# Later row loads, an earlier routing, and weight products laid apart in a four-stage kernel

## The chip, the cores and the metric

One core of a Trainium2 chip runs the whole program. The metric is the device time of one execution in microseconds (us); a run's number is the median over its executions. All data are float32 except where three bfloat16 parts of a tensor are multiplied in place of it.

## The reference

The input is 32 batches of 256 rows of 128 numbers. Four layers follow one another, each reading the layer norm of its input and adding its result to it:

```
x = x + linear_attention(layernorm(x))   # 16 heads, 128 features a head, elu + 1
x = x + experts(layernorm(x))            # top 1 of 8, hidden 512, gelu
x = x + retention(layernorm(x))          # 8 heads, decay mask, gated output
x = x + experts(layernorm(x))            # the same weights again
```

An expert layer takes for every row the expert with the largest gate and computes `score * (gelu(x @ w1[e] + b1[e]) @ w2[e] + b2[e])`.

## The kernel before

**Rows and tiles.** The 8192 rows are 64 tiles of 128 rows, kept in SBUF in `row`, with mean, root, score and token number beside the 128 values. A batch is two tiles.

**Attention.** The five engines run 32 batches, pipelined; an engine's program for a batch is `body(b, p)`, cut into 16 units `s` by an order written out by hand. In each unit TensorE makes one product of the features (`feature`, lines 702 and 705); the rest hangs on numbered units: `values` (line 688) at unit 12 makes v of batch b + 2, ScalarE's `copy_v` (line 860) at unit 13 takes it out, `kv_transposes` (line 727) at unit 13 needs ScalarE's `copy_kvT` of unit 12 and feeds VectorE's `copy_kv` (line 973). Batches 22 to 29 (`ROUTE_AT + 4` on) also make, one expert a batch, the products of `w2` with the gate's matrix (line 793, all four at unit 9), which ScalarE copies at unit 10.

**Routing.** A tile's rows go to their expert by an indirect DMA that GpSimd issues, one for each tile (`Route.scatter`, line 291), to the DRAM tensor `xdisp`. A layer's tiles are routed in two parts, so that the first is done while the layer before still runs: 32 and 32 tiles for the first expert layer, 24 and 40 for the second. The second part is routed by VectorE inside the expert layer (`logits`, `choose`, `scores`, `take_counts`, `running`, `places`, `block_map`), with TensorE's `counts` and ScalarE's `exponentials` between; GpSimd then scatters its tiles, and the block loads of part two (from `SPLIT` on, block 39 or 31) wait for them.

**Expert layers.** 78 blocks of 128 rows (`NBLK`), each of one expert. For block j SyncE loads the rows (line 1103) up to eight blocks ahead (`XB`; it waits for `y_sb` of block j - 8), ScalarE loads the expert's weights (line 1198), VectorE normalises (line 1232), TensorE transposes (line 1132), multiplies into the hidden layer (line 1140) and, two blocks later, out of it (line 1150); VectorE adds bias and residual, and GpSimd scatters the block's result (line 1118, `finished(j)`): to `xres` in DRAM in the first layer, to the output in the second. GpSimd starts with these only when it has scattered part two.

**The first expert layer and the start of retention.** While the first expert layer ends, each engine also does early pieces of retention, hung on the number of blocks left (`early(left)`, called after the block j = 78 - left in that engine's own loop). SyncE waits until blocks 0 to 38 are home in `xres` (`rows_home`, line 1322) and reads four groups of eight tiles back into `row` (`load_rows`, line 1328); GpSimd turns their statistics into roots (`row_root`, lines 1455 to 1466); VectorE normalises batches 0 to 2, TensorE projects 0 and 1, VectorE turns them, and `high` (ScalarE), `rest_of` and `weigh` (GpSimd), `middle` (ScalarE) and `low` (GpSimd) split the result in three bfloat16 parts. After the last block SyncE's `main` stores and restacks the parts of batch 0 (`stack`, lines 1401 and 1406), waits with `rows_home` for the remaining blocks, reads two more groups and only then goes on to batch 1, whose scores (line 1585) wait for it. The retention bodies follow, 32 of them.

**Cuts.** The scatters into `xres` count on one semaphore for each range of blocks between `cuts`. The ring of 42 result buffers is used again from block 42 on: VectorE then waits once for each whole range (`finish`).

## Time and profile before

| | us |
|---|---|
| median of 3 runs (lowest, highest) | 1368.19 (1364.23, 1372.37) |
| the profiled execution | 1365.57 |
| its span, first to last instruction | 1363.8 |
| TensorE matmul busy | 1136.5 |
| VectorE busy | 1035.8 |
| ScalarE busy | 891.0 |
| GpSimd busy | 811.1 |
| mean granted TensorE clock | 0.943 of full speed |

The span is what the sums below are made against. PE is TensorE, PEld its weight loads, DVE VectorE, ACT ScalarE, POOL GpSimd, SP SyncE; `SPq` is the moment at which SyncE issues a DMA. A share of busy time is a mean over four stages with different limits, so the stages are read one by one. In a row of the timeline the bracket at the end is the time for which the engine stood idle before it, and what released it.

### The profile page before, as it was taken

The page shows a single profiled execution, that of the slowest core. Times are in us where ns is not written, and L with a number is a line of the kernel's source. Part 1 is how long each engine was busy: PE and PEld are TensorE (multiplying, and loading weights), DVE is VectorE, ACT ScalarE, POOL GpSimd, SP SyncE. Part 2 cuts the span into 40 slices and gives each one's busy share as a digit, 9 for nine tenths or more (in the row PEclk, how much of TensorE's full clock was granted, in tenths as well). Part 3 has the DMA queues.
Part 4 walks back from the last instruction along what each step waited for, and adds up shares of the span by engine and source line. Part 5 has one row for each costly group of instructions (what it writes and reads, how often), then busy time and mean ns, then how long its engine had stood idle before and what let it go on. Part 6 is the DMA issues. An engine that isn't in the chain of part 4 may idle for free.

```text
span 1363.8 us, 36087 instructions
## 1 busy us (share of the span) xinstructions
PE 1136.5 (83%) x10747; PEld 863.6 (63%) x10747; DVE 1035.8 (76%) x2745; ACT 891.0 (65%) x2091; POOL 811.1 (59%) x1161
## 2 busy tenths in 40 slices
PE   2877777777777888878996978999999998786997
PEld 2444444444444555447996866777777776686996
DVE  1999999999999989886674756778788675463664
ACT  2999999999968989865553443554545444343553
POOL 6444545454536666302777546788877887457775
PEclk8899999999979999789998998999989898798998
DMA  4998743334434324614767555334334343254663
GB/s 100 230 224 242 173 69 69 69 69 69 70 48 88 81 64 87 134 38 156 233 223 218 170 150 145 111 111 121 113 105 113 111 113 97 91 185 160 215 222 123
DMA packets 183511, 177.58 MB, mean 130 GB/s; under 512 B 24940, under 2 KB 150153, under 8 KB 182993
## 3 DMA queue, kind: packets, MB, share of 16 engines
q1 hardware_dynamic: 151680, 116.37, 35.5%
q10 hardware_dynamic: 22608, 41.29, 8.7%
q0 software_dynamic: 9088, 18.25, 4.5%
q8 instruction: 69, 1.13, 0.4%
q14 instruction: 66, 0.53, 0.1%
HBM read 79.69 MB, written 56.84 MB: 100 GB/s over the span
## 4 chain that ended last, share of the span: by engine, by line
PE 42%; issue 14%; POOL 13%; ACT 12%; DVE 10%; DMA 3%; SPq 2%; DVEq 1%; ACTq 1%; POOLq 0%
PE bank L1140 10%; PE bank L1150 9%; ACT a_ex L884 6%; POOL xdisp L291 3%; ACT a_neg L877 3%; DVE a_qphi L966 3%; PE bank L702 3%; PE bank L1552 2%; PE bank L740 2%; PE bank L1653 2%; POOL r_fac L1486 2%; PE bank L1132 1%; PE bank L1604 1%; DVE a_kphi L966 1%; PE bank L1628 1%
## 5 line engine op out<-in xcount | busy, mean ns | idle before, releaser
L884 ACT ACTIVATE a_ex<-a_neg 128x512 f32<-128x512 f32 x512 | 306.2, 629 | 2.2 <-DVE a_neg L952 2.1
L1189 ACT ACTIVATE f_hT<-bank,wc 128x128 f32<-128x128 f32 x624 | 177.8, 368 | 166.0 <-PE bank L1140 144.7
L877 ACT ACTIVATE a_neg<-bank 128x512 f32<-128x512 f32 x288 | 172.8, 600 | 55.3 <-PE bank L702 42.4
L602 POOL TENSOR_TENSOR a_rest<-a_qk,a_parts 128x512 f32<-128x512 f32 x32 | 37.2, 1161 | 239.3 <-ACT a_parts L853 239.3
L1140 PE MATMUL bank<-f_xT,wc 128*128 128x128 f32 x1248 | 172.5, 283 | 7.1 <-DMA wc<-w1b 2.2
L966 DVE SCALAR_TENSOR_TENSOR a_kphi<-bank,a_ex 128x512 f32<-128x512 f32 x256 | 169.1, 681 | 8.2 <-ACT a_ex L884 5.5
L966 DVE SCALAR_TENSOR_TENSOR a_qphi<-bank,a_ex 128x512 f32<-128x512 f32 x256 | 171.3, 680 | 2.0 <-ACT a_ex L884 1.9
L291 POOL DMA_INDIRECT xdisp<-row,posi x128 | 126.1, 985 | 78.0 <-DVE posi L375 42.3
L1150 PE MATMUL bank<-w2s,f_hT 128*128 x1248 | 171.7, 281 | 0.7 <-issue 0.4
L952 DVE TENSOR_SCALAR a_neg<-bank 128x512 f32<-128x512 f32 x224 | 153.0, 683 | 25.0 <-PE bank L702 20.3
L702 PE MATMUL bank<-a_pstk,a_stk 96*128 96x256 bf16 x512 | 100.7, 292 | 81.1 <-DVE a_qphi L966 48.5
L1140 PEld LDWEIGHTS bank<-f_xT,wc 128*128 128x128 f32 x1248 | 158.7, 199 | 10.1 <-issue 7.1
L1150 PEld LDWEIGHTS bank<-w2s,f_hT 128*128 128x128 f32 x1248 | 155.1, 192 | 2.6 <-issue 1.7
L1244 DVE TENSOR_TENSOR yb<-bank,b2bc 128x136 f32<-128x136 f32 (+1 forms) x156 | 46.1, 295 | 115.7 <-PE bank L1150 110.5
L702 PEld LDWEIGHTS bank<-a_pstk,a_stk 96*128 96x128 bf16 x512 | 39.6, 101 | 132.5 <-DVE a_qphi L966 50.4
L1486 POOL TENSOR_TENSOR r_fac<-r_ms,mhalf 128x16 f32<-128x16 f32 x32 | 93.5, 2920 | 29.1 <-DVE r_ms L1878 29.0
L705 PE MATMUL bank<-a_stk,a_pstk 96*128 96x256 bf16 x512 | 93.2, 278 | 10.5 <-DVE a_qphi L966 8.7
L1118 POOL DMA_INDIRECT xres<-yo,oi x78 | 77.1, 988 | 37.0 <-DVE yo L1261 19.3
L1118 POOL DMA_INDIRECT out<-yo,oi x78 | 76.9, 986 | 26.2 <-issue 21.1
L740 PE MATMUL bank<-a_qphi,a_kvS 128*32 128x256 f32 x1024 | 87.1, 416 | 0.0
L1738 ACT COPY r_v<-bank 128x512 f32<-128x512 f32 x32 | 18.7, 586 | 102.3 <-PE bank L1572 102.3
L717 PE MATMUL bank<-a_kphi,a_v 128*32 128x128 f32 x2048 | 83.7, 283 | 0.0
(210 smaller groups left out, 2610.4 us busy)
## 6 DMA issues: line engine op xcount, KB each, us to landing
wc<-w1b ACTq DMA_DIRECT2D x156, 258.0 KB
a_stk<-a_bounce SPq DMA_DIRECT2D x192, 128.0 KB, 4.6
r_stk<-r_bounce SPq DMA_DIRECT2D x384, 64.0 KB
a_bounce<-a_parts SPq DMA_DIRECT2D x32, 384.0 KB, 2.3
r_bounce<-r_parts SPq DMA_DIRECT2D x96, 128.0 KB, 2.3
xdisp<-zrow SPq DMA_DIRECT2D x26, 429.0 KB, 7.9
xb<-xdisp SPq DMA_DIRECT2D x156, 71.5 KB
row<-xres SPq DMA_DIRECT2D x8, 568.0 KB, 4.9
```

What stands on the lines that cost most here:

```text
L291: pool.indirect_dma_start(self.moe["xdisp"][self.layer], bass.IndirectOffsetOnAxis(ap=self.moe["posi"][:, i:i + 1], axis=0), self.buf["row ...
L702: last = nc.tensor.matmul(dst, stk[:, p, pair, 1, t * P:(t + 1) * P], pstk[:, 2 * pair:2 * pair + 2, :], start=True, stop=True)
L740: last = nc.tensor.matmul(AT_BANK[CT * r:CT * (r + 1), g * 256:(g + 1) * 256], kvS[:, 4 * k + r, :], qphi[:, 2 * k + r // 2, r % 2 * 256:( ...
L877: nc.scalar.activation(neg[:, s % 4, :], RING[s % 4][:], ACT.Relu, scale=-1.0).then_inc(neg_act, 1)
L884: nc.scalar.activation(ex[:, s % 4, :], neg[:, s % 4, :], ACT.Exp, scale=-1.0 if s % 2 == 0 or s == 9 else 1.0).then_inc(expd, 1)
L952: nc.vector.tensor_scalar_min(neg[:, s % 4, :], RING[s % 4][:], 0.0).then_inc(neg_dve, 1)
L966: nc.vector.scalar_tensor_tensor(dst, RING[s % 4][:], 0.0, ex[:, s % 4, :], ALU.max, ALU.add).then_inc(phi, 1)
L1118: pool.indirect_dma_start(back["rows"], bass.IndirectOffsetOnAxis(ap=oi[:, at:at + 1], axis=0), yo[:, at, :], None, bounds_check=NT * P - ...
L1140: last = nc.tensor.matmul(h_bank[j % 2][:, k * P:(k + 1) * P], wc[:, j % WB, k * P:(k + 1) * P], xT[:, j % 3, :], start=True, stop=True)
L1150: last = nc.tensor.matmul(y_bank[j % 2][:, None, 0:width], hT[:, j % HB, k * P:(k + 1) * P], moe["w2s"][:, ds(e * HC + k, 1), 0:width], st ...
L1189: nc.scalar.activation(hT[:, j % HB, k * P:(k + 1) * P], h_bank[j % 2][:, k * P:(k + 1) * P], ACT.Gelu, bias=wc[:, j % WB, HID + k:HID + k ...
L1486: nc.gpsimd.tensor_tensor(fac[:], ms[:], buf["mhalf"][:, 0:TPB * RH], ALU.pow).then_inc(root, 1)
```

## The change

In attention the four weight products of a batch stand at units 9 (one), 10 (two) and 11 (one), their copy at unit 12; `values` moves from unit 12 to 13 and `copy_v` from 13 to 14, for every batch. In the first expert layer the scatters into `xres` get a third cut, and the early pieces of retention other numbers of blocks left: most later, GpSimd's `row_root(0)` earlier, batch 1's `middle` in `main`. In the second expert layer the steps of part two's routing stand at blocks 2, 3, 3, 3, 4 and 6 in place of 3, 4, 5, 6, 7 and 9; the first one keeps its own.

```diff
-        back = dict(rows=xres, cuts=(20, 39), out=[... for i in range(3)], ...)
+        back = dict(rows=xres, cuts=(10, 20, 39), out=[... for i in range(4)], ...)
 # attention, TensorE
-                    if s == 9 and known(b) and ROUTE_AT + 4 <= b < ROUTE_AT + 4 + E:
+                    if s in (9, 10, 11) and known(b) and ROUTE_AT + 4 <= b < ROUTE_AT + 4 + E:
                         e = b - ROUTE_AT - 4
-                        pe.wait_ge(at_sb, 2 * b)
-                        pe.wait_ge(bulk["w"], BULK_W)
-                        for k in range(HC):
+                        if s == 9:
+                            pe.wait_ge(at_sb, 2 * b)
+                            pe.wait_ge(bulk["w"], BULK_W)
+                        for k in ((0,), (1, 2), (3,))[s - 9]:
                             last = nc.tensor.matmul(LINEAR[:, k * E:(k + 1) * E], ...)
-                        last.then_inc(mix_ps, 1)
+                        if s == 11:
+                            last.then_inc(mix_ps, 1)
-                    if s == 12 and holds(b, 2):
+                    if s == 13 and holds(b, 2):
                         values(b + 2)
 # attention, ScalarE
-                    if s == 10 and known(b) and ROUTE_AT + 4 <= b < ROUTE_AT + 4 + E:
+                    if s == 12 and known(b) and ROUTE_AT + 4 <= b < ROUTE_AT + 4 + E:
                         nc.scalar.copy(moe["w2s"]...)
-                    if s == 13 and holds(b, 2):
+                    if s == 14 and holds(b, 2):
                         copy_v(b + 2, p)
 # experts: exponentials at STEPS[0], counts at STEPS[2], routing(i) at STEPS[0..5]
+    STEPS = (3, 4, 5, 6, 7, 9) if const else (2, 3, 3, 3, 4, 6)
 # retention, SyncE early
-            if left == 25:
+            if left == 15:
                 rows_home(sp, before, back, 0)
-            if left in (25, 23, 21, 19):
-                g = (25 - left) // 2
-                load_rows(sp, buf, back, g, min(g, 1))
+            if 12 <= left <= 15:
+                load_rows(sp, buf, back, 15 - left, min(15 - left, 1))
```

The other early pieces, by blocks left, before and after:

| engine | piece | before | after |
|---|---|---|---|
| GpSimd | `row_root(0)` | 28 | 32 |
| GpSimd | `rest_of(0)`, `weigh(0)` / `low(0)` | 15 / 13 | 16 / 14 |
| GpSimd | `rest_of(1)`, `weigh(1)` / `low(1)` | 7 / 5 | 5 / 1 |
| VectorE | `normalised(0)` / `(1)` / `(2)` | 21 / 17 / 12 | 17 / 14 / 8 |
| VectorE | `turn(0, 0)` / `turn(0, 1)`, `rotate(0)` | 16 / 14 | 13 / 11 |
| VectorE | `turn(1, 0)` / `turn(1, 1)`, `rotate(1)` | 11 / 9 | 7 / 5 |
| TensorE | `norm_transposes(0)` / `(1)` / `(2)` | 18 / 13 / 6 | 15 / 9 / 4 |
| TensorE | `project(0, ...)`, two halves | 16, 14 | 13, 11 |
| TensorE | `project(1, ...)`, two halves | 11, 9 | 8, 5 |
| ScalarE | `copy_xnT(0)` / `(1)` | 18 / 13 | 15 / 9 |
| ScalarE | `high(0)` / `middle(0)` | 12 / 10 | 9 / 8 |
| ScalarE | `high(1)` / `middle(1)` | 4 / 2 | 3 / in `main` |

## Rows read from the trace of the kernel before

**Rows 1.** Windows by stage: PE, PEld, DVE, ACT, POOL busy, clock, DMA share, GB/s

```profile
612.00:803.00 191.00, 168.62 (x1362) 163.14 (x1363) 120.67 (x509) 97.78 (x326) 120.01 (x131) 0.96 0.63 196
```

**Rows 2.** Chain that ended last, first expert layer: start, us, what

```profile
729.59 2.13 DMA xres<-yo,oi
...
737.82 1.71 PE bank L1140 x8
...
753.35 0.89 PE bank L1140 x8
```

**Rows 3.** Timeline of TensorE at the gap

```profile
737.34 0.47 PE L1132 MATMUL bank<-ident,f_xn 128*128 128x128 f32 x1 [10.53 <-DVE f_xn L1232]
```

**Rows 4.** Timelines of GpSimd and, last row, VectorE, first expert layer

```profile
680.42 1.00 POOL L1118 DMA_INDIRECT xres<-yo,oi  x1 [0.30 <-issue]
...
746.02 0.37 POOL L1455 TENSOR_TENSOR g_both<-row 128x16 f32<-128x16 f32 x1
...
747.99 1.80 POOL L1466 TENSOR_TENSOR row<-g_var,mhalf 128x8 f32<-128x8 f32 x1
...
774.38 1.18 POOL L1470 TENSOR_TENSOR r_rest<-r_qk,r_parts 128x512 f32<-128x512 f32 x1
...
803.21 0.98 POOL L1118 DMA_INDIRECT xres<-yo,oi  x1 [0.30 <-issue]
...
801.22 0.29 DVE L1261 BATCH_NORM_STATS2 yo<-yo 128x6 f32<-128x128 f32 x1
```

**Rows 5.** Timeline of SyncE's issues: start of the first, span, line, count

```profile
699.93 20.03 SPq L1103 DMA_DIRECT2D xb<-xdisp  x11
731.79 0.38 SPq L1328 DMA_DIRECT2D row<-xres  x1
...
806.38 1.50 SPq L1401 DMA_DIRECT2D r_bounce<-r_parts  x2
```

**Rows 6.** Timeline of TensorE at retention's start, scores of batch 1

```profile
821.60 0.61 PE L1585 MATMUL bank<-r_stk 96*128 96x256 bf16 x2 [7.54 <-DMA r_stk<-r_bounce]
```

**Rows 7.** Timelines of VectorE, TensorE and GpSimd, second expert layer

```profile
1185.42 0.48 DVE L319 TENSOR_TENSOR t<-row 128x320 f32<-128x320 f32 x1
...
1202.82 0.18 DVE L375 CAST posi<-pos 128x40 int32<-128x40 f32 x1
...
1189.03 0.47 PE L1132 MATMUL bank<-ident,f_xn 128*128 128x128 f32 x1 [2.47 <-DVE f_xn L1232]
1189.30 1.27 PE L304 MATMUL bank<-oh,ones 128*128 128x320 f32 x2
...
1257.61 0.48 PE L1132 MATMUL bank<-ident,f_xn 128*128 128x128 f32 x1 [11.85 <-DVE f_xn L1232]
...
1252.99 0.96 POOL L291 DMA_INDIRECT xdisp<-row,posi  x1 [0.30 <-issue]
```

**Rows 8.** Windows of a plain batch and one with weight products

```profile
328.84:345.94 17.10, 13.56 (x158) 7.97 (x157) 16.61 (x36) 16.43 (x33) 7.11 (x16) 1.00 0.41 69
444.51:462.34 17.83, 14.14 (x165) 8.92 (x163) 16.69 (x36) 16.63 (x34) 11.06 (x20) 1.00 0.40 84
```

**Rows 9.** The page's DMA issues: count, KB each, median us to landing

```profile
row<-xres SPq DMA_DIRECT2D x8, 568.0 KB, 4.9
```

**Rows 10.** Timelines of ScalarE and TensorE, weight batch first, then plain batch

```profile
467.43 0.60 ACT L877 ACTIVATE a_neg<-bank 128x512 f32<-128x512 f32 x1 [0.68 <-PE bank L705]
...
334.49 0.63 PE L688 MATMUL bank<-a_wqkv,xnT 128*128 128x136 f32 x4
335.46 0.39 PE L705 MATMUL bank<-a_stk,a_pstk 96*128 96x256 bf16 x2 [0.34 <-DVE a_qphi L966]
...
336.93 0.41 ACT L860 COPY a_v<-bank 128x272 f32<-128x272 f32 x1
337.50 0.60 ACT L877 ACTIVATE a_neg<-bank 128x512 f32<-128x512 f32 x1 [0.16 <-PE bank L705]
...
341.20 0.60 ACT L877 ACTIVATE a_neg<-bank 128x512 f32<-128x512 f32 x1 [0.21 <-PE bank L702]
```

More of the change, by code:

```diff
@@ L97, in build @@
         route1 = Route(nc, buf, moe, route_sems, 1, 24)
-        back = dict(rows=xres, cuts=(20, 39), out=[sem(f"rows_out{i}") for i in range(3)], loaded=[sem(f"rows_in{i}") for i in range(3)])
+        back = dict(rows=xres, cuts=(10, 20, 39), out=[sem(f"rows_out{i}") for i in range(4)], loaded=[sem(f"rows_in{i}") for i in range(3)])
         final = dict(rows=out.rearrange("p t d -> (p t) d"), cuts=(31,), out=[sem(f"final_out{i}") for i in range(2)])
@@ L1168, in blocks @@
                     rows_transpose(j + 1)
-                if j == BASE + 5:
+                if j == BASE + STEPS[2]:
                     route.counts(pe, 1, TOTALS, RANKS)
@@ L1213, in blocks @@
                 gelu(j)
-                if j == BASE + 3:
+                if j == BASE + STEPS[0]:
                     route.exponentials(act, 1)
@@ L1263, in routing @@
         def routing(i):
-            if i == 3:
+            if i == STEPS[0]:
                 route.logits(dve, 1)
                 route.choose(dve, 1)
-            if i == 4:
+            if i == STEPS[1]:
                 route.scores(dve, 1)
-            if i == 5:
+            if i == STEPS[2]:
                 route.take_counts(dve, 1, TOTALS, RANKS)
-            if i == 6:
+            if i == STEPS[3]:
                 route.running(dve, 1)
-            if i == 7:
+            if i == STEPS[4]:
                 route.places(dve, 1)
-            if i == 9:
+            if i == STEPS[5]:
                 route.block_map(dve, 1)
@@ L1512, in early @@
         def early(left):
-            if left == 28:
+            if left == 32:
                 row_root(0)
-            if left == 15:
+            if left == 16:
                 rest_of(0)
                 weigh(0, 0)
-            if left == 13:
+            if left == 14:
                 low(0)
-            if left == 7:
+            if left == 5:
                 rest_of(1)
                 weigh(1, 1)
-            if left == 5:
+            if left == 1:
                 low(1)
@@ L1687, in early @@
         def early(left):
-            if left == 18:
+            if left == 15:
                 pe.wait_ge(flow["const"], 16 * len(const))
                 norm_transposes(0, 0)
-            if left == 16:
+            if left == 13:
                 project(0, 0, 0)
-            if left == 14:
+            if left == 11:
                 project(0, 0, 1)
-            if left == 13:
+            if left == 9:
                 norm_transposes(1, 1)
-            if left == 11:
+            if left == 8:
                 project(1, 1, 0)
-            if left == 9:
+            if left == 5:
                 project(1, 1, 1)
-            if left == 6:
+            if left == 4:
                 norm_transposes(2, 0)
@@ L1804, in early @@
         def early(left):
-            if left == 18:
+            if left == 15:
                 copy_xnT(0, 0)
-            if left == 13:
+            if left == 9:
+                high(0, 0)
                 copy_xnT(1, 1)
-            if left == 12:
-                high(0, 0)
-            if left == 10:
+            if left == 8:
                 middle(0)
-            if left == 4:
+            if left == 3:
                 high(1, 1)
-            if left == 2:
-                middle(1)
         def main(begin):
+            middle(1)
             copy_v(0, 0)
@@ L1939, in early @@
         def early(left):
-            if left == 21:
+            if left == 17:
                 dve.wait_ge(bulk["zero"][1], 16 * ZCHUNKS)
                 normalised(0)
-            if left == 17:
+            if left == 14:
                 normalised(1)
-            if left == 16:
+            if left == 13:
                 turn(0, 0)
-            if left == 14:
+            if left == 11:
                 turn(0, 1)
@@ L1950, in early @@
                 running_sum(0)
-            if left == 12:
+            if left == 8:
                 normalised(2)
-            if left == 11:
+            if left == 7:
                 turn(1, 0)
-            if left == 9:
+            if left == 5:
                 turn(1, 1)
```

## The prediction, on record before the run

> **What bounds the kernel now.** I read the busy times by stage first, then the chain that ended last, then the timelines of the engines around each gap in it. One core runs four stages in a row: linear attention (to 612 us), the first expert layer (to 803), retention (to 1175, the last bodies overlapping the next layer's start) and the second expert layer. TensorE is busy for 169 of the first expert layer's 191 us [rows 1], so that layer is TensorE's where nothing stops it, and what matters there is the gaps.
>
> Gap one is in the first expert layer. TensorE stands for 10.53 us before a row transpose [rows 3]. The chain says why: a scattered result row lands (729.59 + 2.13), and only then does SyncE go on [rows 2]. SyncE issued eleven block loads up to 719.9, then stood until the row load at 731.79 [rows 5]: it sits in `rows_home`, which wants blocks 0 to 38 home, while GpSimd sends one block in 1.29 us (0.98 busy, 0.30 between) from 680.42 on [rows 4]. 680.42 + 38 x 1.29 = 729.4. The loads behind that wait are what TensorE lacks. Its first eight products afterwards take 1.71 us, against 0.89 later [rows 2]: the clock has fallen to its lower level, and that block pays about 2 us more.
>
> Gap two is at retention's start. VectorE ends the last block at 801.22 + 0.29 = 801.5, GpSimd's last scatter starts at 803.21 [rows 4], SyncE can store the pieces of batch 1 at 806.38 only [rows 5], and TensorE waits 7.54 us for them, until 821.60 [rows 6].
>
> Gap three is in the second expert layer: 11.85 us until 1257.61. GpSimd still scatters the second part's 40 tiles (last at 1252.99), since their places came at 1202.82 + 0.18 [rows 7].
>
> In attention a plain batch takes 17.10 us with VectorE busy for 16.61; one with a weight product takes 17.83 at full clock [rows 8].
>
> **The change part by part.**
>
> *Row loads and `rows_home` ten blocks later.* SyncE is then at block 63, whose load waits for block 55. Block loads went out at (719.6 - 699.9)/10 = 1.97 us [rows 5], so this is 719.6 + 10 x 1.97 = 739.3; blocks 0 to 38 have been home since 731.7. The gap of 10.5 and the 2.0 of slow clock go. Four loads of 568 KB follow in four blocks; landing takes 4.9 us (median) [rows 9], so the first group is in at 739.8 + 4.9 = 744.7.
>
> *GpSimd's `row_root(0)` four blocks earlier.* It now stands after block 46, reached at 680.42 + 47 x 1.29 = 741.0, and waits 3.7 us for those rows; queued behind it are all later scatters. Its eight operations take 749.8 - 746.0 = 3.8 us [rows 4], so GpSimd is free at 748.5. Then come 30 scatters before the last (38.7 us), two pairs `rest_of` and `weigh` at 2.0 (1.18 and the product behind it [rows 4]) and one `low` at 1.3: the last scatter starts at 748.5 + 38.7 + 5.3 = 792.5. VectorE reaches `normalised(0)` at about 745.5 and waits for the root until 748.5; TensorE feels this one block later as some 3.3 us. The last block is then done at 801.5 - 12.5 + 3.3 = 792.3. Both bounds agree, so the last scatter moves from 803.2 to 792.7 or so: **10.5 us gained**, and SyncE's chain to batch 1, its length unchanged, carries that to TensorE's 821.60.
>
> *The other early pieces, all nearer the end.* Their work is the same. The tightest is ScalarE's `middle(0)`: GpSimd reaches `rest_of(0)` at 748.5 + 16 x 1.29 = 769.1 and ends it at 770.3, some 2 us after ScalarE asks; the activation delayed by this is used by TensorE two blocks later, which covers it (price without that cover: 2 us). `middle(1)` in `main` stands ahead of `copy_v(0)`, at 787 to 789, before the last block is finished. Zero for both.
>
> *Third cut.* Block 42 waits for 10 blocks home and block 52 for 10 more, in place of 20; these were home by 708, six blocks before. Nothing either way.
>
> *Routing of the second part in the second expert layer.* `logits` and `choose` move from after `finish(1)` (1185.4) to after `finish(0)` (1183.5), 3.0 us of VectorE [rows 7]. TensorE's counts now stand ahead of `hidden(3)`, so it waits from 1182.8 until 1186.6 and counts until 1188.7, at the 1.27 us for the first two counts [rows 7] (overlapping its neighbour by 0.2). With two halves of a block at 0.9 each, `finish(1)` ends at 1191.2; scores 0.9, copies 0.8 and sums 2.4 follow without a block between (1195.3), then one block's operations (1.2) and `places` 2.5: 1199.0 against 1202.8. **3.8 us gained**, because 40 scatters at GpSimd's own pace still follow and TensorE still waits for them, 8 us in place of 11.85. Below: if the longer idle time (3.8 us; it was 2.47 [rows 7]) lets the clock fall, counts and block take twice as long, and 1 is left. Above: 5.
>
> *Four products laid apart.* Four at once make ScalarE wait 0.68 us [rows 10] and the batch 0.73 longer [rows 8]. Laid apart, the one at unit 9 is hidden, but all four still stand ahead of the transposes of unit 11 and of unit 12, so most of the wait moves there: ScalarE's copies for those, and its copy for `kv_transposes` behind them, are late in its place. Moving `values` away gives time back only where TensorE waits 0.34 for VectorE anyway [rows 10]. I estimate that 0.53 of the 0.73 reaches `kv_transposes`, and VectorE through it. Gain 0.2 x 8 batches = **1.6 us**. Bounds: nothing, or all 0.73 x 8 = 5.8.
>
> *`values` and `copy_v` one unit later in all 30 batches.* `copy_v` (0.41) today fills the time in which ScalarE waits for unit 14, which leaves 0.16 [rows 10]. Later that time stays empty and `copy_v` delays ScalarE's next operations by 0.4; half of this is taken up by its next idle time, 0.21 [rows 10], the rest by the ones after it (16.43 of 17.10 are busy [rows 8]), and VectorE, the bound, meanwhile has results of ScalarE in hand. TensorE's `values` (0.63) goes into its gap of 0.34 and the one before `kv_transposes`. I take 0; from below 0, from above 0.4 each, or 12.
>
> The Trainium skill has a rule that speaks against the four close row loads: its page "DMA: Bandwidth & Descriptors", section "Queues, rings and completion order", says that descriptors of one ring are consumed in order while the DMA engines take turns between queues. The block loads share SyncE's queue with the row loads, so by it they come in behind all four, and the sum would be about 7 us smaller; no trace here has shown four row loads so close together.
>
> Sum: 10.5 + 3.8 + 1.6 = 15.9. The profiled execution took 1365.57 (span 1363.8), so 1349.7; the median of the runs is 1368.19, 2.6 above it, so 1352.3. I say **1351**.
>
> **The rivals.**
> - *The four row loads crowd the block loads* (0.17). In series the four take 4 x 4.9 = 19.6 us [rows 9]. Block 67, behind them, would land at 739.8 + 19.6 + 2 = 761 and is wanted at 754. Seven more on the last block's 792.3 leaves 3.5 of the 10.5: total 9, **1358**. For it: the block loads are issued on the same engine, between the row loads. Against: eight of them lie ahead of TensorE.
> - *The stall only changes its engine* (0.08). If GpSimd's wait at `row_root` or the pieces near the end hold the last scatter until 800, gap two stays: 3 + 3.8 + 1.6 is 8.4, **1359**.
> - *The clock or the products give more* (0.08). All of 5.8, and 5 for the routing: 21.3, **1346**.
> - *The later `copy_v` is not hidden* (0.12). At 0.4 a batch it takes 12 of the 15.9: **1363**, no change to be told. It decides for slower from 0.75 a batch on (15.9 + 6.8 over 30). `values` and `copy_v` both in series, 0.63 + 0.41, would be 31 us: **1382**. That worst case holds 0.04 of the 0.12. For it: ScalarE is busy for 16.43 of 17.10 us [rows 8]. Against: VectorE, not ScalarE, ends the waits.
>
> **How the numbers follow.** The forecast has 0.55. 1344 to 1361 holds it with its terms' bounds and the first two rivals; the twelve-microsecond case lies outside above. Range 1343 to 1362. A measurement tells 0.5%, 6.8 us, from no change: the forecast, the first and third rival and most of the second are faster by more (0.55 + 0.17 + 0.08 + 0.06), the fourth without its worst case, and a part of the second, are the same (0.08 + 0.02), its worst case is slower (0.04).
>
> **What would show it.** After the change: no wait of 10 us at a row transpose near 737, and SyncE's first row load near 740; GpSimd idle for 3 to 4 us before `row_root(0)`; the last scatter near 793 and the first scores of batch 1 near 811; a GpSimd start of the 40 scatters 3.8 us earlier after the stage begins, and a wait near 8 us at the second part; plain batches still at 17.10. A wait of TensorE for block loads near 754, or a plain batch of 17.3 or more, would make it wrong.

## The result, and the profile after

The change makes the kernel faster by less than forecast: a median of 1358.37 us (1353.15 to 1366.29, 20 runs) against 1368.86 (1360.89 to 1375.09, 20 runs) of the kernel before, a ratio of 0.9936 (95%: 0.9919 to 0.9952). Forecast were 1351 and 15.9 us of gain; the medians give 10.5, the ratio 8.8. The profiled execution took 1356.28 us, span 1354.4, clock 0.955. Lines of the changed kernel stand up to three further down than before (L1132 is now L1135).

The window of its first expert layer, the columns as in [rows 1]:

```profile
612.00:792.00 180.00, 166.20 (x1354) 159.67 (x1352) 119.74 (x509) 99.23 (x328) 119.52 (x131) 0.99 0.66 206
```

The first expert layer ends 11 us earlier, with TensorE busy for 166.2 us where it was 168.6, and at a clock of 0.99 in place of 0.96. Its timelines, TensorE, then SyncE, GpSimd and VectorE, answer to [rows 3], [rows 5] and [rows 4]:

```profile
747.72 0.33 PE L1135 MATMUL bank<-ident,f_xn 128*128 128x128 f32 x1 [2.09 <-DVE f_xn L1235]
...
737.98 0.38 SPq L1331 DMA_DIRECT2D row<-xres  x1
...
744.11 0.69 SPq L1331 DMA_DIRECT2D row<-xres  x1
...
677.98 1.00 POOL L1121 DMA_INDIRECT xres<-yo,oi  x1 [0.30 <-issue]
...
742.77 0.22 POOL L1457 TENSOR_TENSOR g_both<-row 128x16 f32<-128x16 f32 x1 [4.07 <-DMA row<-xres]
...
782.64 0.97 POOL L1121 DMA_INDIRECT xres<-yo,oi  x1 [1.05 <-DVE yo L1264]
...
791.53 0.97 POOL L1121 DMA_INDIRECT xres<-yo,oi  x1 [0.30 <-issue]
...
788.77 0.29 DVE L1264 BATCH_NORM_STATS2 yo<-yo 128x6 f32<-128x128 f32 x1
```

And TensorE at the first scores of batch 1, answering to [rows 6]:

```profile
809.72 0.61 PE L1587 MATMUL bank<-r_stk 96*128 96x256 bf16 x2 [8.11 <-DMA r_stk<-r_bounce]
```

The 10.53 us gap is gone, 2.09 is TensorE's longest wait there. Rows go out from 738 on, 4.71 us later the first have landed, and GpSimd stands 4.07 us for them. The last scatter is at 791.53, 11.7 earlier; but the first one is at 677.98 where it was at 680.42 [rows 4], and those 2.4 us are not this edit's: they come out of attention and the start of the layer. From first scatter to last it is 113.55 against 122.79, so 9.2. The gain is carried on, as forecast: TensorE's first scores of batch 1 come at 809.72, 11.9 earlier, after a wait (8.11 us) about as long as before (7.54).

The second expert layer, TensorE, VectorE and GpSimd, answering to [rows 7]:

```profile
1178.52 1.43 PE L304 MATMUL bank<-oh,ones 128*128 128x320 f32 x2 [3.80 <-DVE oh L332]
1179.74 1.27 PE L305 MATMUL bank<-oh,U 128*128 128x320 f32 x2
1180.81 1.91 PE L1143 MATMUL bank<-f_xT,wc 128*128 128x128 f32 x8
1182.52 1.59 PE L1153 MATMUL bank<-w2s,f_hT 128*128 x8
1183.94 0.27 PE L1135 MATMUL bank<-ident,f_xn 128*128 128x128 f32 x1
1184.05 1.06 PE L1143 MATMUL bank<-f_xT,wc 128*128 128x128 f32 x8
...
1192.84 0.18 DVE L375 CAST posi<-pos 128x40 int32<-128x40 f32 x1
...
1243.09 0.96 POOL L291 DMA_INDIRECT xdisp<-row,posi  x1 [0.30 <-issue]
...
1248.19 0.47 PE L1135 MATMUL bank<-ident,f_xn 128*128 128x128 f32 x1 [5.82 <-DVE f_xn L1235]
```

TensorE stands 3.80 us at the counts of part two and comes out at the lower of its two clock levels: eight products take 1.91 us, a block later 1.06. The places come 10.0 us earlier than before, of which retention's last output had brought 8.0 (1169.96 to 1161.96): the routing gained 2.0. At the split TensorE now waits 5.82 us where it waited 11.85.

Attention's windows, a plain batch and two with weight products, answering to [rows 8], and below them a row of the list of TensorE's waits from 400 to 550 us (us in total, times, longest):

```profile
328.84:345.94 17.10, 13.41 (x158) 7.95 (x157) 16.61 (x36) 16.37 (x34) 7.13 (x16) 1.00 0.39 69
445.04:463.11 18.07, 14.15 (x166) 8.93 (x164) 16.61 (x36) 16.68 (x34) 11.11 (x20) 1.00 0.38 83
481.19:500.85 19.66, 15.94 (x168) 9.69 (x166) 16.82 (x36) 16.73 (x34) 11.12 (x21) 0.91 0.39 77
PE bank L688 <- ACT w2s L913: 5.4, 7, 0.8
```

The list of the kernel before has this row in its place:

```profile
PE bank L727 <- ACT a_kvT L864: 4.8, 7, 0.8
```

Plain batches are as before. A batch with products has not become shorter but, at full clock, a little *longer*: 18.07 in three of them and 17.88 in two, where two of the kernel before took 17.83 and 17.98. One wait of TensorE is gone, that of `kv_transposes` (L727) for ScalarE, 4.8 us over seven batches, and one has come that was not there: `values` (L688) waits 0.77 us a batch for ScalarE's copy of the products. A batch in which the clock falls costs 1.6 to 1.8 us more (19.66).

One profile is a poor judge here, since falls of the clock shift each stage by some us. So for each run below three stretches are given, read from its profile: **A**, from GpSimd's 22nd `a_rest` to its 32nd (the last ten batch steps of attention); **B**, from the first `xres` scatter to retention's first `r_fac`; **C**, from retention's last `r_on` on VectorE (its last output) to the last `out` scatter. B ends behind the wait for batch 1, so it holds both gaps of the first expert layer; C holds the second part's routing. All times in us. The ratio is to the kernel before as it ran beside that kernel, where its median was 1367.6 to 1372.1, so it is not the quotient with 1368.86.

| run | median | ratio to before (95%) | A | B | C |
|---|---|---|---|---|---|
| before | 1368.86 | | 193.7 | 145.4 | 186.1 |
| after | 1358.37 | 0.9936 (0.9919 to 0.9952) | 191.4 | 136.0 | 184.8 |
| e1_early | 1361.02 | 0.9926 (0.9900 to 0.9952) | 201.4 | 137.1 | 188.2 |
| e2_routing | 1365.58 | 0.9941 (0.9909 to 0.9973) | 193.1 | 143.5 | 191.6 |
| e3_attention | 1370.75 | 1.0007 (0.9977 to 1.0038) | 195.9 | 145.3 | 186.8 |
| e4_again | 1361.12 | 0.9906 (0.9870 to 0.9942) | 197.5 | 135.2 | 185.2 |
| e5_products | 1360.33 | 0.9930 (0.9902 to 0.9958) | 189.2 | 146.0 | 186.8 |
| e6_values | 1361.06 | 0.9927 (0.9899 to 0.9955) | 193.2 | 145.6 | 186.5 |
| e7_no_attention | 1362.90 | 0.9941 (0.9914 to 0.9967) | 196.9 | 135.6 | 188.9 |
| e8_counts_behind | 1354.92 | 0.9874 (0.9836 to 0.9912) | 195.9 | 139.1 | 181.1 |
| e9_values_back | 1363.96 | 0.9965 (0.9932 to 0.9999) | 202.9 | 137.8 | 185.9 |
| e10_counts_and_values | 1365.12 | 0.9969 (0.9940 to 0.9998) | 202.9 | 136.6 | 185.0 |
| e11_root_later | 1356.06 | 0.9922 (0.9888 to 0.9956) | 196.5 | 136.7 | 187.0 |
| e12_wait_back | 1367.29 | 0.9999 (0.9970 to 1.0029) | 192.8 | 145.5 | 190.0 |
| e13_copy_back | 1348.14 | 0.9846 (0.9812 to 0.9879) | 187.8 | 135.9 | 182.8 |
| e14_repairs_old_values | 1346.50 | 0.9826 (0.9797 to 0.9856) | 187.7 | 137.9 | 181.7 |
| e15_repairs_late_values | 1345.83 | 0.9830 (0.9796 to 0.9865) | 189.2 | 138.8 | 179.1 |
| e16_routing_counts_behind | 1368.43 | 0.9985 (0.9957 to 1.0013) | 197.4 | 147.0 | 180.5 |
| e17_loads_and_root_back | 1369.95 | 1.0006 (0.9977 to 1.0034) | 200.6 | 146.0 | 182.5 |

### The profile page after: what moved, and what is told of

The parts are those of the page before. It is cut to its first block, busy times and chain, and to the rows that moved or that the text cites. A ratio compares the mean times of both kernels' runs of the same rounds, so it can differ in the third digit from the quotient of the medians.

```text
span 1354.4 us, 36088 instructions
## 1 busy us (share of the span) xinstructions
PE 1136.6 (84%) x10747; PEld 867.4 (64%) x10747; DVE 1032.7 (76%) x2745; ACT 891.7 (66%) x2091; POOL 812.5 (60%) x1161
## 4 chain that ended last, share of the span: by engine, by line
PE 46%; DVE 14%; issue 13%; ACT 12%; POOL 9%; DMA 3%; SPq 2%; DVEq 1%; ACTq 0%; POOLq 0%
PE bank L1143 8%; PE bank L1153 8%; ACT a_ex L886 6%; DVE a_qphi L968 4%; POOL xdisp L291 3%; PE bank L702 3%; ACT a_neg L879 3%; PE bank L740 2%; DVE a_kphi L968 2%; PE bank L1554 2%; PE bank L1655 2%; PE bank L717 2%; POOL r_fac L1488 2%; PE bank L750 1%; PE bank L1606 1%
## 5 line engine op out<-in xcount | busy, mean ns | idle before, releaser
L886 ACT ACTIVATE a_ex<-a_neg 128x512 f32<-128x512 f32 x512 | 309.4, 632 | 2.0 <-DVE a_neg L954 1.9
L1121 POOL DMA_INDIRECT xres<-yo,oi x78 | 77.4, 993 | 24.6 <-issue 18.4
```

The costliest lines, as they stand in the source:

```text
L886: nc.scalar.activation(ex[:, s % 4, :], neg[:, s % 4, :], ACT.Exp, scale=-1.0 if s % 2 == 0 or s == 9 else 1.0).then_inc(expd, 1)
L1121: pool.indirect_dma_start(back["rows"], bass.IndirectOffsetOnAxis(ap=oi[:, at:at + 1], axis=0), yo[:, at, :], None, bounds_check=NT * P - ...
```

## The experiments: the parts alone

The change falls into three parts that touch different code: the early pieces with the third cut, the routing's `STEPS`, and attention's edits. Each was put alone into the kernel before, and the changed kernel was run once more beside them.

```diff
-            if left == 25:
+            if left == 15:
                 rows_home(sp, before, back, 0)
... # and the other early pieces and the third cut
```

> Only the third cut and the early pieces of retention are moved; attention and routing as before. Theory A (the profile's marks): GpSimd's last scatter of the first expert layer moves from 803.2 to about 791.5 and the kernel gains 11.7 us less a chance part of the clock in retention, so 8 to 12 us. Theory B (retention gives the gain back for a reason of its own, 3.9 us of it in the profile of the changed kernel): bodies after the 20th batch are again longer than before and the gain is 7 to 8 us.

```diff
+    STEPS = (3, 4, 5, 6, 7, 9) if const else (2, 3, 3, 3, 4, 6)
... # and the eight places that use it
```

> Only the routing steps of the second expert layer are earlier. Theory A: the clock falls in the longer wait ahead of the counts, the places come 2 us earlier and the kernel gains 2 us. Theory B (my prediction's step): 3.8 us. Rival C: the later dips of the clock take it all, 0.

```diff
+                        for k in ((0,), (1, 2), (3,))[s - 9]:
...
-                    if s == 10 and known(b) and ROUTE_AT + 4 <= b < ROUTE_AT + 4 + E:
+                    if s == 12 and known(b) and ROUTE_AT + 4 <= b < ROUTE_AT + 4 + E:
... # and values at unit 13, copy_v at 14
```

> Only the attention edits. Theory A: plain batches stay at 17.10 us, batches with products take 18.07 in place of 17.83 at full clock, so it loses 2 us where the clock is full and the sum is 0 to 2 us slower. Theory B: laid apart, the products cost fewer falls of the clock, and it gains 1 to 3 us. My prediction's step was a gain of 1.6.

The changed kernel as it is:

> The changed kernel once more, for a second profile and for a time beside its parts. If the parts add, its gain is that of the three others together; theory A says 10 to 12 us. The bodies of retention after the 20th batch show whether the 3.9 us lost there come back (theory B) or change from profile to profile (theory A).

The early pieces give it all (1361.02, as the changed kernel run again, 1361.12), attention nothing (1.0007). The routing alone took 0.9941, more than its stretch C shows (191.6, no gain at all). By these ratios the three parts would add up to 17 us, where the changed kernel has 8.8 and, run again, 12.9; the routing's number does not fit and is taken up at the end.

## The experiments: the wait of SyncE

The changed kernel with `rows_home` alone put back, the loads left where the change has them:

```diff
-            if left == 15:
+            if left == 25:
                 rows_home(sp, before, back, 0)
```

> The changed kernel with SyncE's wait for the first blocks' results where it stood before (25 blocks from the end), the four row loads left at 15 to 12: this puts back the gap of TensorE near 737 alone. By the prediction's first step it costs back 8 to 10 us: first scatter to last 122 to 123 in place of 114. Theory on retention: the kernels without that gap take 343.0 us (mean of five profiles, 340.3 to 344.5) from the first batch's factors to the last one's, those with it 339.6 (five, 337.6 to 341.8), the clock falling longer in the last third; if the gap's absence does that, retention takes 338 to 341 here and the net cost is 5 to 6 us (ratio to before 0.996 to 0.999); if it was chance or another part of the early pieces, 342 to 344 and a net cost of 9 (ratio near 1.000).

Its SyncE, GpSimd's last scatter, and TensorE:

```profile
700.34 45.73 SPq L1106 DMA_DIRECT2D xb<-xdisp  x20
746.12 0.46 SPq L1331 DMA_DIRECT2D row<-xres  x1
...
800.50 0.97 POOL L1121 DMA_INDIRECT xres<-yo,oi  x1 [0.30 <-issue]
...
730.92 0.48 PE L1135 MATMUL bank<-ident,f_xn 128*128 128x128 f32 x1 [5.42 <-DVE f_xn L1235]
731.18 1.92 PE L1143 MATMUL bank<-f_xT,wc 128*128 128x128 f32 x8
```

A gap is back (5.42 us, then products at 1.92), the last scatter is at 800.50, and the whole gain is gone: 1367.29, a ratio of 0.9999. But the expectation said too much with "alone": the row loads, behind the wait, went out only at 746.12, and GpSimd stood 13.3 us for the rows at its root. So this run prices the wait with late rows. The clean one has wait, loads and root at their old places together, all else as changed:

```diff
-            if left == 15:
+            if left == 25:
                 rows_home(sp, before, back, 0)
-            if 12 <= left <= 15:
-                load_rows(sp, buf, back, 15 - left, min(15 - left, 1))
+            if left in (25, 23, 21, 19):
+                g = (25 - left) // 2
+                load_rows(sp, buf, back, g, min(g, 1))
...
-            if left == 32:
+            if left == 28:
                 row_root(0)
```

> The changed kernel with SyncE's wait for the first blocks, the four row loads and GpSimd's root of the first rows all at their old places; the other early pieces, the third cut, the routing and attention as changed. If the wait with what follows from it is the whole gain of the early pieces, TensorE stands 9 to 11 us at a row transpose again, GpSimd has no stand of its own at the root, and from the first scatter of the layer to retention's first factors pass 144 to 147 us (145.5 in seven profiles with the wait, 137.0 in eleven without): a ratio to before of 0.997 to 1.001. If the other early pieces, all later than before, cost or give something of their own, it is 147 to 150 or 140 to 143 us, and the ratio moves by 0.002 to 0.003.

TensorE at the gap, and GpSimd's waits from 700 to 803 us:

```profile
739.34 0.47 PE L1135 MATMUL bank<-ident,f_xn 128*128 128x128 f32 x1 [8.93 <-DVE f_xn L1235]
POOL xres L1121 <- issue: 14.1, 48, 0.3
POOL xres L1121 <- DVE yo L1264: 10.7, 14, 1.4
```

A gap of 8.93 us, no stand of GpSimd at the root, B of 146.0 and a ratio of 1.0006: these three edits are the whole gain, and the other early pieces, the third cut, the routing and attention come to nothing together (the interval leaves them 3 us to gain and 5 to lose). B says how much it is: in the eight profiles that have the wait it is 143.5 to 147.0, mean 145.5; in the eleven without it 135.2 to 139.1, mean 137.0. 8.5 us, not 10.5. In the profile of the changed kernel retention, from the first `r_fac` to the last one, took 3.9 us more than before (343.9 against 340.0), and my theory was that the missing gap brings this about. It fell: the stretch takes 340.9 us in the mean of the eleven profiles without the wait (337.1 to 344.5) and 340.3 in the eight with it (337.6 to 344.4), so the 3.9 us lie within what it varies anyway.

Does GpSimd's stand of 4.07 us before the root cost anything? The changed kernel with `row_root(0)` at 30 blocks from the end:

```diff
-            if left == 32:
+            if left == 30:
                 row_root(0)
```

> The changed kernel with GpSimd's root of the first rows two blocks later, where the rows have landed: GpSimd stands 1.5 us in place of 4.07. Theory A: the last scatter is set by the end of the last block on VectorE and by the piece of batch 1 that stands four scatters ahead of it (GpSimd had already caught up twice, waits of 1.05 and 0.96 us for VectorE near 783): 0 to 0.5 us, the stretch from the first scatter to the last 113.5 to 114.4. Theory B: GpSimd's own queue sets it: then 2.6 us shorter, 111 to 112, and the time 2.6 less than that of the changed kernel.

GpSimd stands 2.8 us at the root (the expectation had 1.5), 1.3 less than 4.07. First scatter to last is 114.58 (681.68 to 796.26), not shorter than the 113.55 and 113.84 of the two profiles of the changed kernel, B is 136.7. Theory A holds: the row at 782.64 above shows GpSimd caught up and waiting for VectorE, so what it loses at 742 it has anyway lost by 783.

## The experiments: attention

> The kernel before with one thing alone: the four weight products of a batch at units 9, 10 and 11, their copy at unit 12; values and copy_v unmoved. By the prediction, a batch with products takes 17.63 us at full clock instead of 17.83 and the whole 1.6 us less. By the theory formed on the trace of the changed kernel (its product batches take 18.07 at full clock) it is the laying apart that makes them longer: 18.05 here, plain batches 17.10, the whole 0 to 2 us longer. Rival: the 0.24 us come from the later values; then 17.8 or less here. No ratio outside 0.997 to 1.003 by any of them: the rows tell them apart, not the times.

(The edit that was run has the copy at unit 11, not 12 as the expectation says.)

The windows of its product batches:

```profile
445.66:463.25 17.59, 14.34 (x166) 8.89 (x165) 16.61 (x36) 16.79 (x34) 11.11 (x21) 1.00 0.39 86
463.25:482.47 19.22, 16.49 (x172) 9.82 (x173) 16.88 (x36) 16.91 (x35) 11.10 (x21) 0.91 0.35 78
```

The products laid apart give 0.24 us a batch (17.59; the forecast had 17.63), as long as their copy is at unit 11; of the last seven batches the clock falls in one only, where it fell in five before. A is 189.2. The ratio, 0.9930, lies outside the 0.997 to 1.003 that the expectation allowed: with the falls the edit is worth 7 us by A (189.2 against 196.5 in the mean of the profiles with attention as before), and not 1.6.

> The kernel before with one thing alone: values and copy_v one unit later, in all 30 batches. By the prediction nothing: plain batches 17.10 us, product batches 17.83. By the rival (the later values make the product batches longer): 18.05 in product batches. By the rival that a later copy_v is not hidden: plain batches 17.3 to 17.5 and 6 to 12 us on the whole, a ratio of 1.004 to 1.009.

No harm in plain batches (17.10), and 17.58 to 17.97 in product batches at full clock: the later values are not what makes them longer.

The changed kernel without both edits:

> The changed kernel with both edits of attention undone. By my theory attention's edits are worth nothing that can be told (product batches 17.83 instead of 18.07 at full clock, so 0 to 2 us less than the changed kernel, minus what falls of the clock make of it): a ratio to the kernel before of 0.989 to 0.994. If the forecast term of 1.6 us holds, it is 1.6 us slower than the changed kernel. It also tells whether retention's last third takes 3.9 us more again, as in the profile of the changed kernel: by the theory that this was the clock's chance there, it need not; by the rival that the change of the first expert layer brings it about, it does (from the first batch's factors to the last r_on 4 us longer than before).

As the changed kernel, within what can be told (0.9941 and 0.9936): the attention edits as they stand are worth nothing that can be told. Then the changed kernel with `values` and `copy_v` at their old units:

```diff
-                    if s == 13 and holds(b, 2):
+                    if s == 12 and holds(b, 2):
                         values(b + 2)
```

> The changed kernel with values and copy_v at their old units 12 and 13; the products stay laid apart, their copy at unit 12. Theory, from the runs so far: laying the products apart gives 0.25 us in each of the eight product batches (17.58 at full clock with the products alone laid apart, 17.83 before), and the later values take it back (17.88 to 18.07 with both). So 17.55 to 17.65 here, and the whole 2 to 4 us shorter than the changed kernel, if falls of the clock leave it: a ratio to before of 0.988 to 0.993. Rival: it is the copy at unit 12 instead of 11 that takes it back; then 17.85 or more here too, and no difference to the changed kernel.

I had expected 17.6 us a batch; it is worse, and the rival, the copy's place, is right. The windows, and the wait of `values` from 400 to 550 us:

```profile
507.85:526.43 18.58, 14.11 (x166) 8.87 (x164) 16.61 (x36) 16.78 (x34) 14.10 (x28) 1.00 0.41 81
526.43:546.35 19.92, 15.58 (x166) 10.43 (x165) 16.72 (x36) 16.83 (x34) 11.06 (x21) 0.91 0.37 75
PE bank L688 <- ACT w2s L913: 8.5, 6, 1.4
```

`values` stands at the unit of the copy now and waits 1.4 us for it. The reason is in the code: the four products are written into `AT_BANK` (under the name `LINEAR`), and `values` writes there next, so it waits for the copy:

```python
                if known(b) and ROUTE_AT + 6 <= b < ROUTE_AT + 6 + E:
                    pe.wait_ge(mixed, b - ROUTE_AT - 1)
```

This wait has always been there; with the copy at unit 10 it was met. The change puts the copy at unit 12 and `values` at 13, one unit for ScalarE to get there and copy. The test is one number:

```diff
-                    if s == 12 and known(b) and ROUTE_AT + 4 <= b < ROUTE_AT + 4 + E:
+                    if s == 11 and known(b) and ROUTE_AT + 4 <= b < ROUTE_AT + 4 + E:
```

> The changed kernel with one thing changed: ScalarE's copy of the four products at unit 11 instead of 12. Theory: values uses the same bank as the products and waits for this copy, 0.77 us in each product batch of the changed kernel (5.4 us over seven of them in its trace), no such wait before; that is what made the products' laying apart cost time. Then here the wait is gone, a product batch takes 17.3 to 17.6 at full clock (17.88 to 18.07 in the changed kernel) and the whole is 2 to 4 us shorter than the changed kernel, plus what the clock makes of it: a ratio to before of 0.986 to 0.992. Rival: the wait is covered by VectorE; then batches stay at 17.9 and the time at that of the changed kernel, 0.990 to 0.994.

Batches of the changed kernel with the copy one unit earlier:

```profile
461.74:479.27 17.53, 14.14 (x166) 8.95 (x165) 16.64 (x36) 16.68 (x34) 11.07 (x20) 1.00 0.40 85
479.27:498.41 19.14, 16.19 (x172) 9.88 (x173) 16.91 (x36) 16.80 (x35) 11.05 (x21) 0.91 0.42 79
```

The list of its waits has no entry of `values` for the copy any more, a batch takes 17.53, one of the last seven has a fall, and the kernel takes 1348.14 us (6 runs): 10 us less than the changed kernel. Four arrangements now show how the wait of `values` and the batch at full clock go together: no wait and 17.53; 0.4 us and 17.59 (e5_products and, further down, e14_repairs_old_values, where the copy is at 11 and `values` at 12); 0.77 and 17.88 to 18.07; 1.4 and 18.58. From these rows I estimate that some 0.35 us of the wait are covered and the rest lengthens the batch. By A the arrangements stand so: as before 196.5 (mean of five profiles, 193.1 to 201.4), as changed 195.8 (seven, 191.4 to 200.6), the copy at 11 188.5 (four, 187.7 to 189.2), copy at 12 with the old values 202.9 (two). At full clock a batch gains 0.35 to 0.54 us (17.53 from 17.88 and 18.07), 3 to 4 us over eight; the rest of the 7.3 are the falls of the clock. Of the last seven batches with products the granted clock fell in five to seven as before (five profiles), in two to five as changed (seven), in one with the copy at 11 (each of four), in six and five with the copy at 12 and the old values. The wait of `values` can't be the whole reason, since the arrangement as before has none and falls as often as any. What in an arrangement brings the falls is not shown.

## The experiments: the second part's routing

In the changed kernel, TensorE's counts go behind the products of their block:

```diff
-                if j == BASE + STEPS[2]:
-                    route.counts(pe, 1, TOTALS, RANKS)
...
                 hidden(j)
                 result(j - 2)
+                if j == BASE + STEPS[2]:
+                    route.counts(pe, 1, TOTALS, RANKS)
```

> The changed kernel, with TensorE's counts of part two behind hidden and result of their block, instead of ahead of them. My theory of the lost routing gain is that TensorE, in order, stands for 3.8 us at the counts until VectorE's choice is there, and comes out of it at the lower clock level (PE rows of 1.9 us in place of 0.9). With block work ahead of the counts the wait is mostly covered: the places come 2 to 3 us earlier after the stage begins than in the changed kernel, the last scatter of part two and the end 2 to 3 us earlier, a ratio to before of 0.989 to 0.993 where the changed kernel has 0.9936 or less. Rival: VectorE's own order (logits, choose, normalised, finish) sets the places whatever TensorE does: then 0 to 0.5 us, and the wait only goes elsewhere.

TensorE there:

```profile
1181.51 0.81 PE L304 MATMUL bank<-oh,ones 128*128 128x320 f32 x2 [2.01 <-DVE oh L332]
1182.15 0.70 PE L305 MATMUL bank<-oh,U 128*128 128x320 f32 x2
...
1182.80 1.06 PE L1143 MATMUL bank<-f_xT,wc 128*128 128x128 f32 x8
```

The wait is 2.01 and in this profile the clock stays up: counts in 0.81 and 0.70 where they took 1.43 and 1.27, the next products in 1.06. The places come 25.7 us after retention's last output (1164.77 to 1190.50), in the profiles with the earlier routing and the counts ahead after 28.2 to 31.3 and with the old routing after 31.1 to 32.9. It is the fastest of the kernels with the copy at unit 12, 1354.92 (6 runs). The routing alone with this repair:

> The kernel before with the earlier routing of part two and with TensorE's counts behind the block's products; nothing else. Places 25.7 us after retention's last output (32.0 before, 29.7 with the earlier routing alone). Theory: of each us that the places gain only a part reaches the end, because the last scatter's landing then falls among the weight loads (4.6 us in place of 2.3 from the last scatter's start to the block load), so 6.3 at the places gives 4 to 5 at the end: a ratio of 0.9965 to 0.997. Rival: it all arrives: 0.9955 or less; or nothing does (the routing alone left retention's last output to the end unchanged, 186.9 before and 187.6 with it): 1.000.

```profile
1190.27 0.81 PE L304 MATMUL bank<-oh,ones 128*128 128x320 f32 x2 [2.02 <-DVE oh L332]
...
1192.08 1.91 PE L1141 MATMUL bank<-f_xT,wc 128*128 128x128 f32 x8
```

So it is not the clock that makes the repair work. After the same wait, 2.02 us, the products take 1.91 here, and the places come 24.4 us after retention's last output, no later than in e8_counts_behind. The clock fell there in three of the five profiles with the counts behind, and their places come first of all, after 24.4 to 24.6. What they share is the block's work ahead of the counts, which covers a part of the wait.

C tells what arrives at the end. The old routing has 186.9 (mean of five profiles, 186.1 to 188.2), the earlier one 186.5 (nine, 182.5 to 191.6): of the 2.6 us at the places (32.1 in the mean of those five after retention's last output, 29.5 in these nine) 0.4, with an error of about 1 us, as widely as the nine scatter. With the counts behind it is 181.5 (five, 179.1 to 185.0), with a like error. The time of this run (0.9985, or 2 us) does not bear out these 5.4 us, nor rule them out: its interval just holds them, and its A and B are above the mean.

Where do the 2.6 us go? From the last scatter of part two to TensorE's first transpose after it pass 4.6 to 5.0 us in the five profiles with the old routing (mean 4.7), 4.9 to 6.9 in the fourteen with the new one (mean 6.0 of the nine with the counts ahead). The first block load of part two in the kernel before (last scatter at 1252.99 [rows 7]), then in e11_root_later (last scatter at 1237.75):

```profile
1255.33 6.85 SPq L1103 DMA_DIRECT2D xb<-xdisp  x6
```

```profile
1242.37 3.78 SPq L1106 DMA_DIRECT2D xb<-xdisp  x5
```

2.3 us and 4.6, the longest of the fourteen. Before, TensorE had stood for 11.85 us and ScalarE had no weights left to load; the DMA share in that stretch was 0.18. Here TensorE works almost up to the split, weight loads run on, and the share is 0.51. That these loads delay the scatter is not shown: in e13_copy_back the share is 0.48 and the block load goes out after 2.5 us. So 1.3 of the 2.6 us are gone between the last scatter and TensorE's first transpose. From there to the end pass 100.1 us in the mean with the old routing and 100.9 with the new one, each within 2 us or so; the 0.8 between them can't be told from chance.

## The repairs together

The counts behind, the values back, the copy left at unit 12:

> The changed kernel with TensorE's counts of part two behind the block's products, and values and copy_v at their old units: both repairs together. If they add up, the second part's places come 25 to 26 us after retention's last output (30.0 in the changed kernel and its like, 25.7 with the counts behind alone), product batches take 17.6, and the whole is 5 to 8 us shorter than the changed kernel: 1350 to 1354, a ratio to before of 0.985 to 0.989. Rival: what the repaired places give is lost at the split, where TensorE waits for VectorE's rows; then 0.988 to 0.992.

They did not add up, 0.9969 where even the rival had 0.992 at most: the places came as expected (25.7), but the old values meet the late copy (A 202.9). Then with the copy at 11 and the root later, the old and the later values:

> The changed kernel with three repairs and values and copy_v at their old units: the copy at unit 11, the counts of part two behind the block's products, the root of the first rows two blocks later. If they add: product batches 17.6 (values still wait 0.4 for the copy), the places 25.7 us after retention's last output, 1347 to 1354, a ratio to before of 0.983 to 0.989. Rival: the clock takes it back, as in the run with the values back and the counts behind: 0.990 to 0.996.

> The same three repairs with values and copy_v one unit later, as in the changed kernel. Theory: no wait for the copy at all, product batches 17.3 to 17.6: as fast as the one with the old values or 1 to 2 us faster: 1345 to 1353, a ratio to before of 0.982 to 0.988. Rival: later values cost in the plain batches what they save: then equal or slower than the other.

Both take some 1346 us, a ratio of 0.983, 12 less than the changed kernel and 23 less than the one before. Old or later values are the same once the copy is early. The root two blocks later, which both have, is worth nothing by e11_root_later.

The three stretches account for most of the times, in these very runs from which their prices are taken. Against the kernel before, the wait is worth 8.5, the counts behind 5.4, the copy at 11 8.0, the copy at 12 with old values -6.4, attention as changed 0.7 and the routing as changed 0.4 us. The sums are 9.6 for the changed kernel (measured: 8.8 by the ratio, 10.5 by the medians, 12.9 by the ratio of its second series), 14.6 for e8_counts_behind (17), 16.9 for e13_copy_back (21, interval 17 to 26), 22 for the last two (23). Two runs do not fit: e2_routing, 0.4 by these prices and 8 by its ratio (interval 4 to 12), and e6_values, 3 by its A and 10 by its ratio (6 to 14). The twelve runs of the latter had a mean clock of 0.954 where the kernel before had 0.943, but where the falls went can't be told from one profile. That stays open.

## Why the prediction was off

The direction and the main mechanism were right; the gain was over-stated, 15.9 for about 10. The time, 1358.37, lies in the forecast range, but by luck in part: it is the first rival's number, and not by the first rival's cause. By the three stretches the terms 10.5, 3.8 and 1.6 came to 8.5, 0.4 and 0.7, so 6.3 are missing. The term that was mis-sized most is the routing's, then SyncE's wait, then the products. (The sum itself gave 1352.3; the 1351 that stands for it has no term.)

- *Row loads and `rows_home` later, with `row_root(0)` earlier (10.5).* Right mechanism, and with its consequences nearly the whole gain; the size is 8.5. SyncE at 737.98 (forecast 739.3), landing 4.71 (4.9), GpSimd's stand 4.07 (3.7), VectorE's wait for the root 2.4 (3.0) and TensorE's 2.09 (3.3) came as worked out or somewhat shorter. What failed is the step "Both bounds agree": GpSimd's queue was counted as if blocks were always there, but it waited 1.05 and 0.96 for VectorE near 783, together 1.4 us more than its usual 0.30 apiece, and `rest_of(1)` and `weigh` stood behind those waits. From first scatter to last that is 113.55, where the forecast had 112.1. The 0.7 us left between 9.2 in this one profile and 8.5 in the means is within what B varies.
- *The other early pieces and the third cut (nothing).* Nothing seen against it: TensorE waits 1.0 us at most at them, and ScalarE's `middle` 1.1 and 1.5 for GpSimd's `rest_of`, where the prediction had some 2 for the first.
- *Routing of the second part (3.8, bound 1).* The lower bound's mechanism came: a wait of 3.80 us, then counts and block at the lower clock, so 2.6 us at the places in the means. And the step "3.8 us gained, because 40 scatters at GpSimd's own pace still follow and TensorE still waits for them" failed beyond them. The scatters kept their pace and TensorE does wait (5.82; the forecast had 8), but 1.3 us more pass between the last scatter and its first transpose, and 0.4, give or take 1, is left at the end.
- *Four products laid apart (1.6).* The gain per batch was right for the edit as I priced it (17.59 with the copy at 11, forecast 17.63), though its price left out the falls of the clock, with which it is worth 7 to 8 us by A. But the change moves the copy to unit 12, and I did not ask who waits for that copy; the prediction has no term for it. `values` does wait, through the bank: 0.7 was left.
- *`values` and `copy_v` one unit later (nothing; rival 12).* Plain batches stayed at 17.10. The rival is out.
- *The four row loads crowd the block loads (rival, 1358).* The time fell on this rival's number, by other causes. The loads were issued between 737.98 and 744.11, and neither VectorE nor TensorE had a wait for a block load near 754. But the four do queue up: in e12_wait_back, where they are as close (issued 1.9, 1.9 and 2.3 us apart) and the landing of each is recorded, they took 4.8, 6.6, 8.2 and 8.8 us, so the last was in 14.9 us after the first was issued, where the rival had 19.6. The changed kernel's profile has only the first one's landing, 4.71. The Trainium skill, page "DMA: Bandwidth & Descriptors", section "Queues, rings and completion order", says that descriptors of one ring are consumed in order, and by that the block loads stand behind the four; the growing times agree with it, and here it cost nothing, since eight blocks were ahead.

## What to carry to other kernels

When an edit moves the *end* of a piece of work (here a copy out of a bank), list who waits for it before pricing the piece itself: one unit of it was worth 7 us by A and 10 by the medians, about as much as all the rest of the change. A step that waits on another engine belongs behind the work that is ready, not ahead of it. And a gain at the head of a chain is to be followed to its last wait: 2.6 us at the places were 0.4, give or take 1, at the end.

## What the hardware showed that was not expected

The same batches of attention took between 193.1 and 201.4 us (A, five profiles of unchanged code), as the clock fell more or less often: a batch that takes 17.5 to 18.1 at full clock mostly takes 19.1 to 19.7 with a granted clock of 0.91. How many are so goes with the arrangement of a batch: one of the last seven with the copy at 11 (each of four profiles), five to seven as before (five). After a stand of 2.0 us TensorE's next eight products took 1.06 us in two profiles and 1.91 in a third, so such a stand does not settle at which level it comes out. The mean clock over a kernel's runs went from 0.943 to 0.957; the four fastest kernels have the four highest, though among the others time and clock do not go together (0.9495 at 1367.29, 0.9455 at 1362.90).
